# Spreading expert weights over the partitions: DMAs in place of selection matmuls, with two reorderings

### Which function is being tuned?

```python
# layers 0 and 1, before any attention: per head, with ctx (2, 154, 96)
k, v = ctx @ Wk, ctx @ Wv          # 16 heads of 64; the kernel folds Wq into k and Wo into v
# layer 1, feed-forward part (shapes: b=2, t=512, c=128, e=16, d=64)
rw = gating(hidden, sim_matrix, gates)                      # (b, t, e), softmax over active experts
q = einsum('bte,bted->btd', rw, einsum('btc,ecd->bted', hidden, q_proj))   # k, v alike
scores = where(causal, q @ k.T / 8, -inf)
attn = softmax(scores) @ v
out = einsum('bted,edc->btc', attn[:, :, None, :] * rw[..., None], o_proj)
```

### Which lines change?

The 32 selections for q, k and v are replaced: TensorE transposes the weights (fp32) to 16 rows of 512 tokens, ScalarE copies them to SBUF, and a DMA writes them to a scratch in device memory. One DMA for each sequence and expert then reads one row back, broadcast to 128 partitions, into one of six buffers. VectorE's product reads that buffer. The selections for the output projection and for layer 2 stay, and their transposes come two steps later. VectorE does the first sequence's attention step after the next pair's products, one pair later than before.

In the preparation of keys and values, the remainder's matmuls of two blocks (four heads) are issued together after the second, VT has three buffers, and KT's keys are packed. The third attention's preparation and one update of X come earlier.

```diff
-            if n >= 2 and blk % 2 == 0:
-                pe.wait_ge(S["vor_sb"], n // 2)
             for b in range(B):
                 for j in range(2):
...
-            for b in range(B):
-                for j in range(2):
-                    r = slice(64 * j, 64 * j + 64)
-                    q = 32 * (2 * (blk % 2) + j)
-                    mm = pe.matmul(bank[5 + 2 * j][q:q + 32, b * C:(b + 1) * C], VT[r, n % 2, b, P:KPAD],
-                                   w(f"wo{l}", 128, 128 * blk)[r, :], start=True, stop=True)
+            if blk % 2:
+                if n >= 3:
+                    pe.wait_ge(S["vor_sb"], n // 2)
+                for b in range(B):
+                    for h in range(4):
+                        m, r = n - 1 + h // 2, slice(64 * (h % 2), 64 * (h % 2) + 64)
+                        mm = pe.matmul(bank[5 + 2 * (h % 2)][32 * h:32 * h + 32, b * C:(b + 1) * C], VT[r, m % 3, b, P:KPAD],
+                                       w(f"wo{l}", 128, 128 * (m % HEAD2))[r, :], start=True, stop=True)
...
         if i == at["turn"] and kind == "pe":
+            pe_rt(eng, b)
+        if i == at["turn"] and kind == "act":
+            act_rt(eng, b)
+        if i == at["turn"] + 2 and kind == "pe":
             pe_rwT(eng, b)
...
+    def pe_rt(pe, m):
+        pe.wait_ge(S["rw"], m + 1)
+        bank6(pe, "rt_sb", m + 1)
+        for i in range(TPB):
+            mm = pe.transpose(bank[6][0:NE, i * P:(i + 1) * P], RW[m][:, i, :], ident)
+        mm.then_inc(S["rt_psum"], 1)
+
+    def act_rt(act, m):
+        act.wait_ge(S["rt_psum"], m + 1)
+        act.activation(RT[:, m, :], bank[6][0:NE, :], ACT.Copy).then_inc(S["rt_sb"], 1)
+
+    spread = [VOM[0][:, i // 3, 4 + 4 * (i % 3):8 + 4 * (i % 3), :].rearrange("p h c -> p (h c)") for i in range(6)]
+
+    def sp_spread(sp, r):
+        b, e = divmod(r, NE)
+        if e == 0:
+            sp.wait_ge(S["rt_sb"], b + 1)
+            sp.dma_start(r_rows[NE * b:NE * (b + 1), :], RT[:, b, :]).then_inc(out_r, 16)
+            sp.wait_ge(out_r, 16 * (b + 1))
+        if r >= 6:
+            sp.wait_ge(S["ys_ready"], r - 5)
+        sp.dma_start(spread[r % 6], r_rows[r:r + 1, :].to_broadcast([P, SEQ])).then_inc(in_r[r % 6], 16)
...
-        if o in (10, 11, 13, 15):
-            prepare(eng, kind, [2], (10, 11, 13, 15).index(o) - 5)
+        if 9 <= o <= 12:
+            prepare(eng, kind, [2], o - 14)
...
-            if e % 2 == 0 and r + 2 < 2 * NE:
-                pe_select(pe, r + 2, sel1[:, (e + 2) % NE, :], b + 1 + (e + 2) // NE)
...
-            dve.wait_ge(S["r_psum"], r + 1)
+            dve.wait_ge(in_r[r % 6], 16 * (r // 6 + 1))
             if r >= 4:
                 dve.wait_ge(S["qkv_psum"], r // 2 - 1)
-            dve.tensor_tensor(weighted[r % 4], YT[:, b, 1:], rbank(r)[:, :], ALU.mult).then_inc(S["ys_ready"], 1)
+            dve.tensor_tensor(weighted[r % 4], YT[:, b, 1:], spread[r % 6], ALU.mult).then_inc(S["ys_ready"], 1)
...
-            elif e % 2:
-                dve_f1_slot(dve, 0, e // 2)
+            elif e % 2 and e > 1:
+                dve_f1_slot(dve, 0, e // 2 - 1)
...
-                if o == 9:
+                if o == 8:
                     dve_f1_done(eng, 0)
...
+            for r in range(B * NE):
+                sp_spread(sp, r)
```

More of the change, by code:

```diff
@@ L106, in build @@
     KT = sb("KT", [P, 2, B, KPAD])
-    VT = sb("VT", [P, 2, B, KPAD])
+    VT = sb("VT", [P, 3, B, KPAD])
     st6 = sb("st6", [P, 2, 6])
@@ L145, in build @@
     left = sb("left", [P, TPB, NE])
+    RT = sb("RT", [NE, B, SEQ])
+    r_rows = nc.dram_tensor("r_rows", (B * NE, SEQ), F32).ap()
     q1 = sb("q1", [64, SEQ])
@@ L189, in build @@
     out_done = sem("out_done")
+    out_r = sem("out_r")
+    in_r = [sem(f"in_r{i}") for i in range(6)]
     names = ("warm_ready", "setup_pool", "mask_ready", "tg_ready", "botg_ready", "w8_step", "w8_ready",
@@ L194, in build @@
              "f8", "f8b", "f8t_psum", "f8t_sb", "f0_psum", "f0_16", "f0_b",
-             "y_psum", "y_sb", "sq", "sqs", "rns", "lg_psum", "gate", "gate_act", "rw", "rw_ready", "rwt_psum", "t3_step",
+             "y_psum", "y_sb", "sq", "sqs", "rns", "lg_psum", "gate", "gate_act", "rw", "rw_ready", "rwt_psum", "rt_psum", "rt_sb", "t3_step",
              "r_psum", "ys_ready", "qkv_psum", "stack", "vt1_sb", "v_psum", "v_sb", "q1_sb", "k1_sb", "cs", "cmax", "cexp", "cnorm", "ct_psum", "ct_sb", "ca_psum", "cr", "adup_ready",
@@ L263, in build, with keys @@
     HEAD2 = 8
+    def keys(n):
+        return KT[:, n % 2, :, :].rearrange("p b k -> p (b k)")[:, 0:B * KEYS].rearrange("p (b k) -> p b k", b=B)
     def pe_pre16(pe):
@@ L294, in pe_pre16 @@
                 r = slice(64 * j, 64 * j + 64)
-                mm = pe.matmul(bank[2 + j][:, 0:B * KEYS], w(f"wqT{l}", 128, 128 * blk)[r, :], KT[r, n % 2, :, 0:KEYS],
+                mm = pe.matmul(bank[2 + j][:, 0:B * KEYS], w(f"wqT{l}", 128, 128 * blk)[r, :], keys(n)[r, :, :],
                                start=True, stop=True)
@@ L308, in pe_pre16 @@
                     wo = w(f"wo{l}", 128, 128 * blk)[r, :]
-                    pe.matmul(bank[4 + 2 * j][:, b * C:(b + 1) * C], VT[r, n % 2, b, 0:P], wo, start=True, stop=True)
-            for b in range(B):
-                for j in range(2):
-                    r = slice(64 * j, 64 * j + 64)
-                    q = 32 * (2 * (blk % 2) + j)
-                    mm = pe.matmul(bank[5 + 2 * j][q:q + 32, b * C:(b + 1) * C], VT[r, n % 2, b, P:KPAD],
-                                   w(f"wo{l}", 128, 128 * blk)[r, :], start=True, stop=True)
+                    mm = pe.matmul(bank[4 + 2 * j][:, b * C:(b + 1) * C], VT[r, n % 3, b, 0:P], wo, start=True, stop=True)
+            if blk % 2:
[6 more added lines that the diff above has]
+                                       w(f"wo{l}", 128, 128 * (m % HEAD2))[r, :], start=True, stop=True)
             mm.then_inc(S["vo_psum"], 1)
@@ L322, in kt @@
                 act.wait_ge(S["g_psum"], n - 1)
-            act.activation(KT[:, n % 2, :, :], bank[0][:, 0:B * KPAD].rearrange("p (b k) -> p b k", b=B), ACT.Copy,
+            act.activation(keys(n), bank[0][:, 0:B * KPAD].rearrange("p (b k) -> p b k", b=B)[:, :, 0:KEYS], ACT.Copy,
                            scale=SCALE[n // HEAD2]).then_inc(S["kt_sb"], 1)
@@ L386, in vt @@
             dve.wait_ge(S["kv_psum"], n + 1)
-            if n >= 2:
+            if n >= 3:
                 dve.wait_ge(S["vo_psum"], n - 1)
-            dve.tensor_copy(VT[:, n % 2, :, :], bank[1][:, 0:B * KPAD].rearrange("p (b k) -> p b k", b=B)).then_inc(S["vt_sb"], 1)
+            dve.tensor_copy(VT[:, n % 3, :, :], bank[1][:, 0:B * KPAD].rearrange("p (b k) -> p b k", b=B)).then_inc(S["vt_sb"], 1)
         vt(0)
@@ L796, in gate @@
         if i == at["turn"] and kind == "pe":
+            pe_rt(eng, b)
+        if i == at["turn"] and kind == "act":
+            act_rt(eng, b)
+        if i == at["turn"] + 2 and kind == "pe":
             pe_rwT(eng, b)
-        if i == at["turn"] and kind == "act":
+        if i == at["turn"] + 2 and kind == "act":
             act_rwT(eng, b)
@@ L948, in pe_rwT @@
         mm.then_inc(S["rwt_psum"], 1)
-    T3_READ = [0, 0, 2 * NE + 8, 2 * NE + 16]
+    T3_READ = [0, 0, 8, 16]
+    def pe_rt(pe, m):
[17 more added lines that the diff above has]
+        sp.dma_start(spread[r % 6], r_rows[r:r + 1, :].to_broadcast([P, SEQ])).then_inc(in_r[r % 6], 16)
     def act_rwT(act, m):
@@ L1061, in pe_f1_qkv @@
     def pe_f1_qkv(pe, b):
-        if b == 0:
-            pe_select(pe, 0, sel1[:, 0, :], 1)
-            pe_select(pe, 1, sel1[:, 1, :], 1)
         for e in range(NE):
@@ L1084, in pe_f1_qkv @@
                 mm.then_inc(S["qkv_psum"], 1)
-                if r + 2 < 2 * NE:
-                    pe_select(pe, r + 2, sel1[:, (e + 2) % NE, :], b + 1 + (e + 2) // NE)
                 if b:
@@ L1263, in dve_f1_out @@
         r = OUT1 + o
-        dve.wait_ge(S["r_psum"], r + 1)
+        dve.wait_ge(S["r_psum"], o + 1)
         if e == 0:
@@ L1443, in weigh @@
         def weigh(n):
-            dve.wait_ge(S["r_psum"], r2(n) + 1)
+            dve.wait_ge(S["r_psum"], r2(n) - OUT1 + 1)
             dve.wait_ge(S["gelu_ready"], n + 1)
```

### What did one profiled run look like?

How to read it: one execution, slowest core, us unless ns; L and a number is a source line. 1 busy time by engine, 2 the same in 40 slices (tenths; PEclk the granted TensorE clock), 3 DMA queues, 4 the chain that set the end, 5 groups by cost and what they waited for, 6 DMA issues and landing times.

```text
span 542.0 us, 11228 instructions
## 1 busy us (share of the span) xinstructions
PE 503.2 (93%) x3997; PEld 348.5 (64%) x4002; DVE 337.3 (62%) x960; ACT 271.7 (50%) x955; POOL 107.8 (20%) x236
## 2 busy tenths in 40 slices
PE   7999799999999999999898889797999999999986
PEld 3555478888888888878333234485877664666663
DVE  0355478898988888796553223456884555576632
ACT  2556588888876777776001112312865333343431
POOL 0000101111124121310200001605221011245243
PEclk8999999999999999999999899999999999999999
DMA  8900400000000000000000000000000000000000
GB/s 234 346 3 2 155 2 2 1 2 2 2 0 2 2 1 2 0 2 2 0 1 0 1 1 0 1 1 0 2 1 2 1 1 1 3 2 2 22 2 20
DMA packets 5286, 11.22 MB, mean 21 GB/s; under 512 B 912, under 2 KB 3312, under 8 KB 4848
## 3 DMA queue, kind: packets, MB, share of 16 engines
q1 hardware_dynamic: 4416, 9.88, 5.7%
q10 hardware_dynamic: 816, 0.64, 0.5%
HBM read 9.99 MB, written 0.52 MB: 19 GB/s over the span
## 4 chain that ended last, share of the span: by engine, by line
PE 80%; DVE 10%; issue 4%; ACT 3%; DMA 1%; POOL 1%; SPq 0%; POOLq 0%; DVEq 0%; ACTq 0%
PE psum L531 12%; PE psum L598 10%; PE psum L578 5%; PE psum L1075 5%; PE psum L1481 4%; PE psum L1556 3%; PE psum L1082 3%; PE psum L1408 3%; PE psum L599 3%; PE psum L1395 2%; PE psum L274 2%; PE psum L1030 2%; PE psum L1257 2%; PE psum L295 2%; PE psum L309 2%
## 5 line engine op out<-in xcount | busy, mean ns | idle before, releaser
L556 ACT ACTIVATE E<-psum,nm 128x154 f32<-128x154 f32 x288 | 110.2, 396 | 48.4 <-DVE nm L546 24.8
L531 PE MATMUL psum<-G,xT 128*128 128x308 f32 x256 | 82.2, 428 | 1.8 <-ACT E L556 1.0
L598 PE MATMUL psum<-VOM,PT 128*128 128x128 f32 x576 | 76.4, 275 | 0.5 <-DVE X L617 0.4
L598 PEld LDWEIGHTS psum<-VOM,PT 128*128 128x128 f32 x576 | 70.0, 192 | 1.0 <-DVE X L617 1.0
L556 ACT ACTIVATION_READ_ACCUMULATOR E<-psum,nm 128x1 f32 x288 | 60.5, 210 | 0.0
L568 DVE TENSOR_TENSOR NM<-E,rr 128x512 f32<-128x512 f32 x72 | 50.0, 694 | 2.5
L585 ACT ACTIVATE PT<-psum 128x640 f32<-128x640 f32 x72 | 50.6, 703 | 1.6 <-PE psum L579 1.6
L531 PEld LDWEIGHTS psum<-G,xT 128*128 128x128 f32 x256 | 41.8, 190 | 12.0 <-issue 6.1
L578 PE MATMUL psum<-cf_sb,NM 128*128 128x128 f32 x288 | 43.7, 274 | 4.0 <-ACT PT L585 3.2
L578 PEld LDWEIGHTS psum<-cf_sb,NM 128*128 128x128 f32 x288 | 33.8, 140 | 19.3 <-issue 9.0
L1075 PE MATMUL psum<-w_sb 128*128 128x512 f32 x64 | 35.5, 640 | 9.5 <-DVE w_sb L1098 9.5
(11 more groups left out here) (258 smaller groups left out, 964.2 us busy)
## 6 DMA issues: line engine op xcount, KB each, us to landing
w_sb<-in_w SPq DMA_DIRECT2D x1, 2056.0 KB, 7.3
w_sb<-in_w SPq DMA_DIRECT2D x1, 1610.0 KB, 13.9
w_sb<-in_w SPq DMA_DIRECT2D x7, 192.0 KB, 7.4
w_sb<-in_w SPq DMA_DIRECT2D x4, 256.0 KB, 7.2
w_sb<-in_w SPq DMA_DIRECT2D x1, 1024.0 KB, 10.8
cb_sb<-in_cbf SPq DMA_DIRECT2D x1, 992.0 KB, 15.0
X<-in_x SPq DMA_DIRECT2D x1, 512.0 KB, 13.1
rows_sb<-in_rows ACTq DMA_DIRECT2D x1, 396.0 KB, 4.7
```

The costliest lines, as they stand in the source:

```text
L531: mm = pe.matmul(dst, lhs, G[l % 2][:, t // TPB, h:h + 2, :], start=True, stop=(l != 1))
L556: a = act.activation(E[:, u % 2, j, 0:KEYS], sview(u)[j // 2][:, (j % 2) * KEYS:(j % 2 + 1) * KEYS], ACT.Exp, bias=nm[:, u % 2, j:j + 1], ...
L598: pe.matmul(o, PT[:, u % 2, j, :], VOM[l % 2][:, t // TPB, 4 * g + j, :], start=(g == 0 and j == 0), stop=False)
```

### What were the times without the change?

| what | value |
|---|---|
| median of three runs | 541.77 us |
| the profiled execution | 544.47 us, span 542.0 us |
| TensorE busy | 503.2 us (93% of the span) |
| VectorE busy | 337.3 us (62%) |
| ScalarE busy | 271.7 us (50%) |
| TensorE's share of the chain that ended last | 80% |
| q and k of the experts (L1075) | 64 matmuls, 35.5 us busy |
| v of the experts (L1082) | 64 matmuls, 17.3 us busy |
| selections (L1030), all uses | 64 matmuls, 24.4 us busy |
| last keys' values (L314) | 128 matmuls, 10.0 us busy |

### Faster or slower?

Change in run time: -2.8%.

The changed kernel takes 527.96 us, median of four runs (526.25 to 529.88), against 542.25 us before, the median of four; the ratio is 0.9724, 95% interval 0.9654 to 0.9794.

The account below looks back on a forecast made before the run. The prediction took TensorE to bound the kernel at both places; 13 us from the expert stretches, 3 from the preparation and 1.5 from the third attention made 17.5 us, plus one for the clock, giving 523 us, 80% between 517 and 532.

Parts of the forecast that it names:

- TensorE bounds both places, the experts and the preparation of keys and values: In the two expert stretches TensorE was busy 28.5 of 30 us and 37.3 of 44 us; its chain share was 80%.
- 32 selections off TensorE, 7.4 us: In the expert stretches, 32 selection matmuls leave TensorE, each counted at 0.23 us, 7.4 us in all.
- eight transposes on it, 1.5 us back: In the expert stretches, the eight new transposes on TensorE cost about 1.5 us.
- Some 7 of 8.2 us of idle time back, from VectorE's attention step one pair later: In the expert stretches, the later step and products free of two PSUM banks let VectorE run ahead, some 7 us back.
- The other half of the reason given: In the expert stretches, products no longer tied to two PSUM banks help VectorE run ahead; part of some 7 us.
- Expert stretches 13 us less: Both expert stretches together: 7.4 us of selections plus 7 us of idle time, less 1.5 us of transposes.
- DMAs bring 256 KB in 0.75 us, six buffers cover the latency: In the expert stretches, 256 KB are needed every 1.9 us; at 350 GB/s they take 0.75 us, with six buffers covering latency.
- The strongest way to the other side, 2.9 us each: In the expert stretches, slow broadcast reads make 32 need 93 us against 74, kernel about 557 us; chance of slower 0.08.
- Preparation 3 us less, by four column groups at a time: In the preparation, paired last keys' matmuls go twice as fast: 4.3 us over 16 blocks, counted as 3 us.
- Earlier preparation of the third attention, 1 to 2 us: Preparing the third attention earlier may give 1 to 2 us more, counted as 1.5 us.
- One us for the clock: One us added for TensorE's clock, 0.96 where it idled before the change.

### Why was the prediction right, and which terms were off?

The prediction was 523 us, with a range of 517 to 532; measured were 527.96 us. The main cause of the gain is VectorE's order in the second sequence, not the DMAs that the change is named after. The experts' q, k and v are made in two stretches, one for each sequence, which took 74.0 us together before and 60.5 us after. With nothing but VectorE's attention step moved behind the next pair's products, all selections kept, they fell to 64.5 us; with nothing but the DMAs in place of the selections they fell to 68.3 us, and 1.7 us of that fall was TensorE's clock.

- *TensorE bounds both places, the experts and the preparation of keys and values.* Right for the second sequence and the preparation: after the change TensorE was busy 30.0 of 30 us in the second sequence. In the first, its waits for VectorE grew from 1.8 to 3.1 us: with the selections gone TensorE comes earlier to products that VectorE makes behind other work. Some 0.6 of the 1.3 us more are waits behind VectorE's gating for the second sequence. That part fell only from 33.7 to 32.0 us.
- *32 selections off TensorE, 7.4 us; eight transposes on it, 1.5 us back.* The price of one selection was right (with the attention step moved alone, the next matmul starts 0.22 us after a selection), and the transposes were cheaper, 0.11 us each from start to start. But the net came to 4.0 us and not 5.9, the same with VectorE's old order (less the 1.7 us of clock) and with its new one. What is missing is mostly in the first sequence: the 1.3 us of added waits and some 0.9 us at the starts of the matmuls behind waits.
- *Some 7 of 8.2 us of idle time back, from VectorE's attention step one pair later.* Right: the moved step alone took away all 6.5 us of waits in the second sequence, about 1 us lost at the starts after them, and a stretch at 0.56 to 0.58 of the clock that had cost 1.7 us; 9.5 us in all, 7.8 without the clock. The other half of the reason given, that products free of PSUM banks let VectorE run ahead, was wrong: with the DMAs and the old order the waits were 6.48 us, against 6.46 before.
- *Expert stretches 13 us less.* Measured 13.5, of which 1.7 us is the clock. That it came so near is partly luck: the DMAs gave 1.9 us less than forecast, the order 0.8 us and the clock there 1.7 us more.
- *DMAs bring 256 KB in 0.75 us, six buffers cover the latency.* The conclusion was right: three buffers did as well as six, and two made the stretches 5.7 us longer. The price stays open: with every broadcast doubled they moved 243 GB/s, so 256 KB take 1.08 us at most, with the DMA engines not busy all the time. The strongest way to the other side, 2.9 us each, was far off.
- *Preparation 3 us less, by four column groups at a time.* Right, and for the reason given: sixteen passes took 0.57 us where eight had taken 0.56, over the stage the remainder's matmuls took 4.6 us and not 9.0, and 3.5 us of the 4.4 remained. In a kernel with ScalarE's copies one block later the stage fell by another 1.4 us, so the copies did show, as was allowed for.
- *Earlier preparation of the third attention, 1 to 2 us.* This step failed. With its old place put back, the kernel took 529.11 us against 527.96, a difference within the noise. The stretch from the first output matmul to the third attention's first scores is 29.2 us with the old place and 29.5 us with the new one where the clock has no dip.
- *One us for the clock.* The dip in the second sequence, which the forecast had read, did go (0.96 to 1.00 there in the profiles, 1.7 us), but the medians don't show a gain from it: the clock still dips elsewhere in some executions. The changed kernel's spans were 524.4 and 525.0 us at a granted clock of 1.0 and 527.2 and 528.1 us at 0.994 and 0.99, and the kernel before reached 1.0 as well in some (538.7 to 539.1 us).

So the mechanism held, and the sum was too large. Of the 18.5 us added up, the full clock leaves 15.0: 11.8 of 13 in the expert stretches, 3.5 of 3 in the preparation, 0.3 us lost instead of 1.5 won by the third attention's place, and none of the one for the clock. Measured are 14.3 us by the medians and 13.7 to 14.7 us at the full clock. The profiles show 0.2 us more between the preparation and the experts and 0.3 us more behind the third attention's first scores; no run says why.

### What carries over to other kernels?

Look at the program order of the engine that others wait for before you buy it time: one step moved behind the next pair's products gave more (7.8 us at the full clock) than taking 32 matmuls off the bounding engine (4.0 us). When an operand moves from PSUM to SBUF, look at what GpSimd does at that moment, and move its work to a stage that doesn't mind. A stretch of waits on TensorE can cost twice, first as idle time and then as a lower clock.

### What did the runs show of the hardware?

- A VectorE product (128 x 512, f32) with both operands in SBUF took up to 2.73 us while GpSimd worked, four of them 7.50 us, and 0.67 to 0.75 us with GpSimd's work elsewhere. Each of the four ended 0.54 to 0.55 us after the GpSimd instruction that it had overlapped. With one operand in PSUM it took 0.67 to 0.69 us beside the same GpSimd work. GpSimd was slowed as well: its two 128 x 512 products took 3.38 us together there and 2.48 us in the changed kernel. The Trainium skill, page "SBUF — State Buffer", section "Who interferes with whom", says that a VectorE instruction with two SBUF inputs contends with a GpSimd instruction that reads SBUF. The trace agrees.
- On TensorE, matmuls of 64 rows by 32 columns went twice as fast on four column groups as on two: sixteen passes in 0.57 us, eight in 0.56. The Trainium skill, page "TensorE: Matmul & The Clock Gate", section "Why this matters for your kernels", says that outputs on distinct column groups run at the same time, and that row and column groups compose; the trace agrees.
- One row of 2 KB broadcast to 128 partitions (256 KB) landed 3.2 to 3.6 us after its issue; with twice the traffic it landed after 4.8 us, and the queue kept 243 GB/s up over 34 us.
- The same kernel's executions differ by the granted clock: with the DMAs alone, the span was 535.1 us at 1.0, 539.9 us at 0.991 and 541.4 us at 0.987; span times clock is 532.7 to 535.1 us in all eight executions of its median.
